# The second four heads' keys of round 1 through a buffer that GpSimd pads, and round 2's keys made tile by tile beside them

**Profile.** How to read it: one execution, slowest core, us unless ns; L and a number is a source line. 1 busy time by engine, 2 the same in 40 slices (tenths; PEclk the granted TensorE clock), 3 DMA queues, 4 the chain that set the end, 5 groups by cost and what they waited for, 6 DMA issues and landing times.

```text
span 276.1 us, 5891 instructions; the slowest of 8 cores (271.8 to 276.1 us)
## 1 busy us (share of the span) xinstructions
PE 244.1 (88%) x2011; PEld 187.1 (68%) x2011; DVE 202.5 (73%) x499; ACT 180.0 (65%) x512; POOL 103.0 (37%) x172
## 2 busy tenths in 40 slices
PE   4686999999999998899987988569898989898983
PEld 1254646666757576799975766458787879797862
DVE  3279678959758666895757776778788888878874
ACT  2133686777555516558958655778788988888870
POOL 4066970472202176998010000004445261707001
PEclk9759999999979999999999999959999999999998
DMA  5994000000008089800000000000000000000000
GB/s 106 238 305 108 1 2 1 2 0 1 2 0 305 2 290 291 305 0 2 0 4 0 0 2 4 0 0 2 2 0 2 2 2 0 2 4 1 2 1 21
DMA packets 3085, 13.92 MB, mean 50 GB/s; under 512 B 528, under 2 KB 1008, under 8 KB 2672
## 3 DMA queue, kind: packets, MB, share of 16 engines
q1 hardware_dynamic: 3056, 13.54, 16.6%
HBM read 13.41 MB, written 0.13 MB: 49 GB/s over the span
## 4 chain that ended last, share of the span: by engine, by line
PE 65%; DVE 16%; ACT 6%; issue 6%; DMA 3%; POOL 2%; SPq 1%; POOLq 0%; DVEq 0%; ACTq 0%
PE ps L926 10%; PE ps L938 9%; PE ps L730 6%; PE ps L963 6%; PE ps L713 5%; PE ps L702 5%; DMA cst<-in_cst 3%; PE ps L834 3%; DVE r_nm L1635 2%; PE ps L815 2%; DVE w L1641 2%; PE ps L1004 2%; DVE parts L1648 2%; PE ps L741 1%; ACT kpad L1317 1%
## 5 line engine op out<-in xcount | busy, mean ns | idle before, releaser
L1258 ACT ACTIVATE pq<-ps,r_nm 128x256 f32<-128x256 f32 (+1 forms) x112 | 56.0, 510 | 5.0 <-DVE r_nm L1635 3.3
L926 PE MATMUL ps<-kpad,parts 128*128 128x256 f32 (+1 forms) x224 | 47.0, 329 | 4.7 <-DVE kpad L1744 2.5
L1635 DVE TENSOR_REDUCE r_nm<-ps 128x2 f32<-128x512 f32 (+1 forms) x64 | 43.5, 684 | 9.5 <-PE ps L926 9.2
L938 PE MATMUL ps<-cst,pq 128*128 128x128 f32 x256 | 39.7, 278 | 6.2 <-DVE w L1641 5.1
L1146 ACT ACTIVATE pq<-ps,nm 128x508 f32<-128x508 f32 x32 | 21.9, 685 | 26.2 <-DVE nm L1462 26.1
L938 PEld LDWEIGHTS ps<-cst,pq 128*128 128x128 f32 x256 | 29.5, 142 | 11.6 <-issue 6.1
L926 PEld LDWEIGHTS ps<-kpad,parts 128*128 128x128 f32 x224 | 31.9, 196 | 8.0 <-issue 7.8
L547 POOL TENSOR_SCALAR kpad<-k_hi 32x256 fp32r<-32x256 f32 x40 | 16.0, 400 | 44.4 <-ACT k_hi L1285 41.6
L1264 ACT COPY w<-ps 128x512 f32<-128x512 f32 x32 | 18.8, 588 | 11.5 <-PE ps L938 10.9
L1641 DVE COPY w<-ps 128x512 f32<-128x512 f32 x32 | 21.9, 684 | 3.0 <-PE ps L938 3.0
L1258 ACT ACTIVATION_READ_ACCUMULATOR pq<-ps,r_nm 128x1 f32 x112 | 23.2, 207 | 0.0
(11 more groups left out here) (241 smaller groups left out, 527.9 us busy)
## 6 DMA issues: line engine op xcount, KB each, us to landing
raw<-in_raw SPq DMA_DIRECT2D x1, 3840.0 KB, 22.6
w<-in_w1T SPq DMA_DIRECT2D x1, 2048.0 KB, 9.3
w<-in_w2T SPq DMA_DIRECT2D x1, 2048.0 KB, 9.7
probs<-in_up SPq DMA_DIRECT2D x2, 512.0 KB, 11.2
w_qo<-in_w_qo SPq DMA_DIRECT2D x2, 256.0 KB, 9.5
w_qo<-in_w_qo SPq DMA_DIRECT2D x1, 512.0 KB, 12.7
w_kvc<-in_w_kv SPq DMA_DIRECT2D x2, 192.0 KB, 8.1
...
```

The costliest lines, as they stand in the source:

```text
L926: last = mm(ps[:, score_bank(i, u), nk * n:nk * n + nk], qs[:, g, 128 * t:128 * t + 128], all_keys(r, part, 4 * g + j), start=(part == 0), ...
L938: last = pe.transpose(ps[:, 2 + u % 2, 128 * n:128 * n + 128], pq[:, at % 4, 128 * n:128 * n + 128], ident)
L1258: last = a.activation(pq[:, place % 4, nk * n:nk * n + nk], ps[:, score_bank(i, u), nk * n:nk * n + nk], ACT.Exp, bias=r_nm[:, t, h:h + 1] ...
L1635: v.tensor_reduce(r_nm[:, t, 4 * g + at[0]:4 * g + at[-1] + 1], ps[:, score_bank(i, u), :].rearrange("p (n k) -> p n k", n=len(at)), AX.X, ...
```

**Old kernel.**

| | us |
|---|---|
| median of 3 runs (lowest to highest) | 278.93 (278.82 to 281.33) |
| profiled execution | 277.86 |
| its span, slowest core (core 6) | 276.1 |
| spans of the 8 cores | 271.8 to 276.1 |
| TensorE busy in the span | 244.1 (88%) |
| VectorE busy | 202.5 (73%) |
| ScalarE busy | 180.0 (65%) |
| GpSimd busy | 103.0 (37%) |

**Computes.**

```python
x = x + tanh(g_xattn[0]) * L0_xattn(layernorm(x), ctx)      # 16 heads of 64, LoRA, 4 IPA tokens
x = x + tanh(g_ffn[0])   * L0_ffn(layernorm(x))             # 8 experts, top 2
x = x + tanh(g_xattn[1]) * L1_xattn(layernorm(x), ctx)      # 8 heads of 16, 512 keys
x = x + tanh(g_ffn[1])   * L1_ffn(layernorm(x))             # six attention nodes, below

nodes = {-1: inputs}; lind = 0
for c in range(6):
    nsrc = min(c + 1, 5); snode = c - nsrc
    eq, ek, ev = lind + nsrc - 1, lind, lind + nsrc // 2
    q = ew[c, 0] * (nodes[c - 1] @ We[eq] + be[eq])
    k = ew[c, 1] * (nodes[snode] @ We[ek] + be[ek])
    v = ew[c, 2] * (nodes[snode + nsrc // 2] @ We[ev] + be[ev])
    nodes[c] = act_w[c] * mha(q, k, v, Wq[c], Wk[c], Wv[c], Wo[c]) + q      # 8 heads of 16, 256 queries, 256 keys
    lind += nsrc
return layernorm(nodes[5], ln_g, ln_b)
```

**Modification.** The second four heads of round 1 no longer go to `kpad` directly. For each tile ScalarE writes their high parts in one 128 x 128 instruction into `k_first`, a new place in the tile `parts`, and VectorE their low parts likewise; GpSimd then copies eight strips of 32 x 256 from there into `kpad`, four high and four low (semaphores `k1_hi`, `k1_lo`, `k1_pads`). The scores of (2, 2) and (2, 3) wait for those.

Round 2's keys move to the front: `second_keys(t)` projects them into bank 3 behind `first_keys(t)`, one tile at a time, and `key_hi(1)` and `key_lo(1)` follow in step 2 (on ScalarE before its first exponential, on VectorE between the row maxima of (2, 1) and (2, 2)). They were made at the end of step 2 and, for `key_lo(1)`, in step 3. `node_keys(1)` is gone. `turn(2, 1)`, which writes bank 3, waits for `key_lo(1)`; `node_values(0)` and `node_keys(2)` wait for the low parts in banks 4 and 5.

Two smaller moves: VectorE's `widen(1)` stands ahead of its copy of unit (1, 6), and TensorE turns the IPA probabilities ahead of `out_pair(5)` and not of `out_pair(7)`.

```diff
-FIRST_KEYS = [(t, n) for g in range(2) for t in range(TT) for n in range(4 * g, 4 * g + 4)]
+FIRST_KEYS = [(t, n) for t in range(TT) for n in range(H1 // 2)]
...
-        qs, qt, k_lo = of_parts(0), of_parts(1), of_parts(2)
+        qs, qt, k_lo, k_first = (of_parts(n) for n in range(4))
...
             pool.wait_ge(Z["x3_rstd"], TT)
+            for part, done in ((0, "k1_hi"), (1, "k1_lo")):
+                pool.wait_ge(Z[done], TT)
+                for n in range(H1 // 2, H1):
+                    rows = slice(32 * (n % 4), 32 * (n % 4) + 32)
+                    g.tensor_scalar(kpad[rows, 0, part, n, :], k_first[rows, part, :].bitcast(F32), 1.0, 0.0,
+                                    ALU.mult, ALU.add).then_inc(Z["k1_pads"], 1)
...
             for j in range(max(OUT_AT.values()) + 1, PAIRS - 1):
+                if j == PAIRS - 3:
+                    pe.wait_ge(Z["ipa_probs"], 1)
...
                 out_pair(j)
...
-                    if r == 1:
+                    if r == 1 and h < H1 // 2:
                         pe.wait_ge(Z["k0_hi" if part == "a" else "k0_lo"], FIRST_KEYS.index((TT - 1, h)) + 1)
+                    elif r == 1:
+                        pe.wait_ge(Z["k1_pads"], (0 if part == "a" else H1 // 2) + h - H1 // 2 + 1)
...
+                if (i, u) == (TT, 1):
+                    pe.wait_ge(Z["nk_lo_done"], 2)
...
+            def second_keys(t):
+
+                if t == 0:
+                    pe.wait_ge(*copied(TT - 1, UNITS[0] - 1))
+                for g in range(2):
+                    last = mm(ps[:, 3, N * g + 128 * t:N * g + 128 * t + 128], f_k[:, 1, 128 * g:128 * g + 128],
+                              nodes[:, 0, 128 * t:128 * t + 128], start=True, stop=True)
+                if t == TT - 1:
+                    last.then_inc(Z["nk_full"], 1)
...
             first_keys(0)
+            second_keys(0)
             x3_T(1)
             first_keys(1)
+            second_keys(1)
...
-                    if r < NODES:
+                    if 1 < r < NODES:
                         node_keys(r)
...
-            for m, (t, n) in enumerate(FIRST_KEYS):
...
+            for t in range(TT):
+                if t == 1:
                     node_out(1)
                 act.wait_ge(Z["k0_full"], t + 1)
...
+                a.activation(k_first[:, 0, 128 * t:128 * t + 128], ps[:, 4 + t, 128:256], ACT.Identity,
+                             bias=f_b[:, 2, 0, 1:2]).then_inc(Z["k1_hi"], 1)
+                for n in range(H1 // 2):
+                    rows = slice(32 * n, 32 * n + 32)
+                    a.activation(kpad[rows, 0, 0, n, 128 * t:128 * t + 128], ps[rows, 4 + t, 0:128], ACT.Identity,
+                                 bias=f_b[rows, 2, 0, 0:1]).then_inc(Z["k0_hi"], 1)
+            key_hi(1)
...
+            widen(1)
             copy_even(*units[-2])
-            widen(1)
             x3_norm(0)
...
+                v.scalar_tensor_tensor(k_first[:, 1, 128 * t:128 * t + 128], ps[:, 4 + t, 128:256], f_b[:, 2, 0, 1:2],
+                                       k_first[:, 0, 128 * t:128 * t + 128].bitcast(F32), ALU.add, ALU.subtract).then_inc(Z["k1_lo"], 1)
...
                 r_row_max(i, 1)
+                if i == TT:
+                    key_lo(1)
...
-                if t == 1 and r < NODES:
+                if t == 1 and 1 < r < NODES:
                     key_lo(r)
```

More of the change, by code:

```diff
@@ L772, in _ @@
             for j in range(max(OUT_AT.values()) + 1, PAIRS - 1):
+                if j == PAIRS - 3:
+                    pe.wait_ge(Z["ipa_probs"], 1)
+                    for t in range(TT):
+                        last = pe.transpose(ps[0:H0 * IPA, 0, 128 * t:128 * t + 128], pi[:, t, :, :].rearrange("p h i -> p (h i)"), ident)
+                    last.then_inc(Z["ipa_T"], 1)
                 out_pair(j)
[L775 to L778, removed]
             out_pair(PAIRS - 1)
@@ L1012, in node_values @@
                 pe.wait_ge(Z["r_inv_done"], TT * c + TT)
+                if c == 0:
+                    pe.wait_ge(Z["k0_lo"], len(FIRST_KEYS))
+                    pe.wait_ge(Z["k1_lo"], TT)
                 if c:
@@ L1284, in key_hi @@
                 for g in range(2):
-                    a.activation(k_hi[:, g, :], ps[:, 4, N * g:N * g + N], ACT.Identity,
+                    a.activation(k_hi[:, g, :], ps[:, 3 if c == 1 else 4, N * g:N * g + N], ACT.Identity,
                                  bias=f_b[:, 2, c, g:g + 1]).then_inc(Z["nk_hi_done"], 1)
@@ L1307, in _ @@
             act.wait_ge(Z["f_b_done"], 1)
-            for m, (t, n) in enumerate(FIRST_KEYS):
-                if m == 4:
+            for t in range(TT):
+                if t == 1:
                     node_out(1)
                 act.wait_ge(Z["k0_full"], t + 1)
[L1313 to L1318, removed]
+                a.activation(k_first[:, 0, 128 * t:128 * t + 128], ps[:, 4 + t, 128:256], ACT.Identity,
[5 more added lines that the diff above has]
+            key_hi(1)
             for i in range(TT, STEPS):
@@ L1331, in _ @@
                 r_exp(i, 3)
-                if t == 0 and r < NODES:
+                if t == 0 and 1 < r < NODES:
                     key_hi(r)
@@ L1647, in key_lo @@
                 for g in range(2):
[L1648 removed]
+                    v.scalar_tensor_tensor(k_lo[:, g, :], ps[:, 3 if c == 1 else 4, N * g:N * g + N], f_b[:, 2, c, g:g + 1], k_hi[:, g, :],
                                            ALU.add, ALU.subtract).then_inc(Z["nk_lo_done"], 1)
@@ L1736, in _ @@
             q_stack(2)
[L1738 to L1744, removed]
-                                       ALU.add, ALU.subtract).then_inc(Z["k0_lo"], 1)
-            for m in range(12):
-                first_key_lo(m)
+            for t in range(TT):
+                for n in range(H1 // 2):
+                    m = FIRST_KEYS.index((t, n))
+                    dve.wait_ge(Z["k0_hi"], m + 1)
+                    rows = slice(32 * n, 32 * n + 32)
+                    hi, lo = (kpad[rows, 0, part, n, 128 * t:128 * t + 128] for part in range(2))
+                    v.scalar_tensor_tensor(lo, ps[rows, 4 + t, 0:128], f_b[rows, 2, 0, 0:1], hi.bitcast(F32),
+                                           ALU.add, ALU.subtract).then_inc(Z["k0_lo"], 1)
+                v.scalar_tensor_tensor(k_first[:, 1, 128 * t:128 * t + 128], ps[:, 4 + t, 128:256], f_b[:, 2, 0, 1:2],
+                                       k_first[:, 0, 128 * t:128 * t + 128].bitcast(F32), ALU.add, ALU.subtract).then_inc(Z["k1_lo"], 1)
             for i in range(TT, STEPS):
@@ L1755, in _ @@
                     widen(i - 1)
-                else:
-                    for m in range(12, len(FIRST_KEYS)):
-                        first_key_lo(m)
                 r_row_max(i, 1)
+                if i == TT:
+                    key_lo(1)
                 if i > TT:
```

5 lines of the change are left out of this document (3 added, 2 removed).

**Outcome.** Faster: a run takes 0.86% less time than it did.

The changed kernel takes 277.75 us (median), the kernel before beside it 279.96: a ratio of 0.9914 [0.9890, 0.9937], or 2.4 less; the prediction was 277.0, with 1.9 less. The ratio leaves out executions in the chip's slower state, which the two medians hold. The whole interval but its lower end lies within 1% of no change.

A forecast was written before the change was run, and what follows sets the result against it. TensorE holds 65% of the chain; in the edited stretch it idles 2.49 for VectorE's last key strip, and the clock falls. Gains 1.65 + 0.05 + 0.2 = 1.9 off the median 278.93 give 277.0; forecast 275.8 to 277.9, range 275.3 to 278.4.

The forecast's parts named there:

- The start: Start of round 1: the earlier widen(1) gains 0.3, which ScalarE's k1_hi eats before first_keys(1).
- step 3: Round 1, tile 1 (128 queries): key_lo(1) leaving VectorE gains between 0 and 0.3; 0.05 taken.
- One sign: Sign to look for in the profile after: TensorE's slow clock around step 2 (round 1, tile 0) shorter than 6.7.
- Unit (2, 2): Two heads of round 1, tile 0: scores start at 180.94, released by exp(2, 0), not 182.08; gain 1.14.
- Other cores: Gain up to turn(2, 3), 1.0 on core 6 to 2.65 on cores losing more to the slow clock; 1.65 taken.
- The terms beside it: The sum's two smaller gains: 0.05 in round 1, tile 1, and 0.2 from the earlier IPA transposes.
- IPA transposes: Moved ahead of two out_pairs, they spare L782 its 0.20 wait for ScalarE's copy of piT: gain 0.2.
- The clock comes back early: Rival, chance 0.17: TensorE at 2.4 GHz from before (2, 2), turn(2, 3) at 185.65; time 276.3, or 274.6.
- VectorE holds GpSimd out: Rival, chance 0.12: GpSimd's two low strips each wait 0.69 for VectorE, (2, 2) starts at 181.42; time 277.5.
- The strips are the bound: Rival, chance 0.06: GpSimd's strips cost 1.64 each, (2, 3) waits until 185.7; 1.55 slower, 280.5.

The follow-up runs named there:

- a1_changed: The changed kernel run again without further edits, as base for other runs; ratio to the kernel before 0.9934 [0.9905, 0.9963].
- e2_round2_only: The kernel before with only round 2's keys moved to the front, its sixteen strips kept; ratio to the kernel before 1.0018 [0.9989, 1.0047].
- e7_warm_before: The kernel before with 37 idle turns in TensorE's pauses to hold the clock up; ratio to the kernel before 0.9939 [0.9911, 0.9967].
- e6_four_more: The changed kernel with four useless 32 x 256 strips on GpSimd ahead of its low strips; ratio to the kernel before 0.9981 [0.9948, 1.0014].

**Why the prediction was right and wrong.**

By its steps, in distance from the start of first_keys(1), its 175.60 taken off:

| step | predicted | measured |
|---|---|---|
| scores of (2, 0) | 2.40 | 2.27 |
| key_hi(1) done | 3.5 | 3.38 (core 4) |
| GpSimd's low strips start | 3.5 | 3.38 (core 4) |
| first exponential of step 2 | 4.3 | 4.10 mean (3.92 on core 4, up to 4.23) |
| (2, 2), released by ScalarE | 5.34 | 5.22 mean (5.04 to 5.36) |
| turn(2, 3) | 11.5 | 11.39 mean of six cores; 9.68 and 9.69 on the other two |

**Right.** The start gained and gave back the same (0.21 and 0.24; the prediction said 0.3 each). `k1_hi` cost 0.37, the strips 0.46, and the wait at (2, 2) went from the low strips to the exponential with GpSimd hidden, by 0.65 instead of 0.9. turn(2, 3) waits for ScalarE's exponential. key_lo(1) brought step 3 nothing (7.30 to 7.35; 0.05 was predicted), as its exponential stays last there. One sign failed on the profiled core: the slow clock was to be shorter than 6.7 and took 6.8 on core 4.

**Unit (2, 2)** gains 1.39 on the mean (6.61 to 5.22), not 1.14. Half of the 0.25 is the baseline: 6.61 against core 6's 6.48, as on cores 4 and 7 the clock had fallen before first_keys(1), which took 1.22 there and not 0.71. The other half is the changed kernel's own course, 5.22 against 5.34: where the scores of (2, 0) began at a clock still at 1.00, the row maximum came earlier than costed, on core 4 0.94 behind them (178.42 - 177.48) and not 1.15.

**Failed: the term "Other cores", 1.65.** The changed kernel's own course was right on the six cores that slowed (11.39 against 11.5). The baseline was not. Core 6, whose rows carried the steps, was the quickest of eight before: 12.48 in D, against 13.49 on the mean. TensorE spent 6.8 at 0.50 there (windows of 0.5 from 162 to 190), against 10.2 on six cores and 13.7 on core 4. And TensorE's queue, with node_keys(1) on it, was later elsewhere: turn(2, 3) started 0.27 behind the end of exp(2, 3) on core 6, 0.74 on the mean and 1.36 on core 4. Between core 6 and core 4 I leaned to core 6, "whose rows carry the steps". From the mean the same course gives 13.49 - 11.5 = 2.0, and the two cores that never slowed bring the mean gain to 13.49 - 10.96 = 2.53: 1.92 from the earlier exponential, 0.61 from the queue (0.74 to 0.13). The time at 0.50 falls from 10.2 to 6.0 on the mean (8.1 in a1_changed). That is the miss: 2.5 in place of 1.65. The terms beside it, 0.25, came to about nothing (A, B, E and the transposes: +0.21 - 0.24 - 0.05 + 0.08), so 2.5 by the stages, 2.4 by the time, against 1.9. That the median of 277.75 lies only 0.75 from 277.0 is partly luck: the kernel before took 1.03 more beside it than the 278.93 that the forecast started from, and the gain was 0.5 larger.

**IPA transposes, 0.2.** From the last L748 (L754 after) to the product with `piT` it is 3.35 before (100.62 to 103.97, core 6) and 3.27 after:

```profile
98.44 0.44 PE L754 MATMUL ps<-cst,a_wide 128*128 128x128 f32 x2
...
101.71 0.71 PE L789 MATMUL ps<-vw,piT 64*128 64x128 f32 x4
...
117.35 0.94 PE L857 MATMUL ps<-raw 128*128 128x128 f32 x6 [0.37 <-DMA raw<-in_raw]
```

So 0.08, not 0.2. The third row holds what is new in the chain's 11% of DMA: a transfer issued at 94.22 lands after 23.1, and TensorE waits 0.37 for it on this core. From L789 to L857 it is 15.64 here, 15.7 on two more cores, and 15.1 to 15.2 on the other five; before it was 15.1 on all. No edit touches that transfer, and single cores of e2_round2_only and e7_warm_before, where the transposes stand at their old place, show 15.7 too; why it lands late was not tried. It is not the main reason that the profiled execution is only 1.3 under the profile of before. From the slowest core then (6) to the slowest now (4), the stretch A + B + D + E falls from 25.76 to 24.65, by 1.1 and not 2.45, since core 6 was the quickest of eight there.

**The rivals.** *The clock comes back early* was given 0.17, and it is what cores 0 and 3 did (9.7, predicted 185.65 - 175.60 = 10.05 for it), though there the clock never fell. It is a case core by core, not execution by execution, and here neither was the slowest core. On the other six the clock was back 9.6 behind first_keys(1) on the mean, where the forecast had 185.0 - 175.60 = 9.4 and the kernel before 11.4. The Trainium skill, "TensorE: Matmul & The Clock Gate", Part 1, says that activity releases the throttled state; the trace agrees so far that with the pauses filled all eight cores stay at 1.00 there.

*VectorE holds GpSimd out* did not happen: the four low strips took 1.84 beside row maxima and key_lo(1), the high ones 1.84 too. The Trainium skill, "SBUF — State Buffer", "Who interferes with whom", says that a VectorE instruction with at most one SBUF input, outside the two-port modes, does not contend with GpSimd. The row maxima read PSUM alone, key_lo(1) and the low parts read PSUM and one tile in SBUF, and the trace agrees.

*The strips are the bound* falls with 0.46 a strip; e6_four_more shows what it would have looked like, 1.2 later at (2, 2).
